# Gathers of 127 partitions, with the last row of every column fetched by SyncE

**Trace summary.** How to read it: one execution, slowest core, us unless ns; L and a number is a source line. 1 busy time by engine, 2 the same in 40 slices (tenths; PEclk the granted TensorE clock), 3 DMA queues, 4 the chain that set the end, 5 groups by cost and what they waited for, 6 DMA issues and landing times.

```text
span 541.7 us, 5935 instructions
## 1 busy us (share of the span) xinstructions
PE 296.3 (55%) x1932; PEld 241.1 (44%) x1932; DVE 192.0 (35%) x668; ACT 236.5 (44%) x755; POOL 394.0 (73%) x425
## 2 busy tenths in 40 slices
PE   0128375472744828267472735629365462686775
PEld 0117264361634717155361624517254361565664
DVE  3016052161704416052251704416062251703652
ACT  0126264271724527164261724527163361723752
POOL 6777777777777777777777777777777777777740
PEclk9997758576676666767576575855768575797897
DMA  6333333333333333333333333333333333332110
GB/s 187 26 27 28 27 26 27 26 28 25 28 28 26 28 27 26 26 28 27 27 27 27 28 27 27 26 27 28 27 27 27 27 26 27 28 25 28 27 21 1
DMA packets 14367, 16.34 MB, mean 30 GB/s; under 512 B 7169, under 2 KB 7425, under 8 KB 14209
## 3 DMA queue, kind: packets, MB, share of 16 engines
q0 software_dynamic: 13312, 13.66, 30.9%
q1 hardware_dynamic: 578, 2.19, 1.2%
q10 hardware_dynamic: 448, 0.14, 0.1%
HBM read 15.95 MB, written 0.01 MB: 29 GB/s over the span
## 4 chain that ended last, share of the span: by engine, by line
POOL 72%; issue 23%; PE 2%; DMA 1%; ACT 1%; DVE 0%; POOLq 0%
POOL gathered L195 72%; PE ps_mlp L429 1%; ACT gram L128 1%; DMA gathered<-in_table,row_idx 1%; DMA raw_idx<-in_x_cat 0%; POOLq L41 0%; PE ps_gram L411 0%; PE ps_mlp L422 0%; PE ps_mlp L437 0%; DVE feats L153 0%; DVE top L333 0%; ACT scores L248 0%; PE ps_trans L380 0%; POOLq L192 0%; DVE wrapped L299 0%
## 5 line engine op out<-in xcount | busy, mean ns | idle before, releaser
L195 POOL DMA_INDIRECT gathered<-in_table,row_idx x416 | 392.9, 944 | 128.0 <-issue 126.5
L380 PE MATMUL ps_trans<-ident,gathered 128*128 128x128 f32 x208 | 48.0, 359 | 196.8 <-DMA gathered<-in_table,row_idx 196.6
L128 ACT COPY gram<-ps_gram 32x56 f32<-32x56 f32 x512 | 132.8, 259 | 36.0 <-PE ps_gram L411 29.1
L128 DVE COPY gram<-ps_gram 32x56 f32<-32x56 f32 x512 | 131.7, 257 | 44.1 <-PE ps_gram L411 36.1
L138 ACT COPY feats<-ps_trans 64x256 f32<-64x256 f32 (+1 forms) x120 | 54.4, 453 | 212.5 <-PE ps_trans L380 211.4
L411 PE MATMUL ps_gram<-feats 64*128 64x128 f32 x1024 | 109.6, 386 | 29.3 <-ACT gram L128 13.3
L380 PEld LDWEIGHTS ps_trans<-ident,gathered 128*128 128x128 f32 x208 | 30.2, 179 | 211.8 <-issue 189.3
L138 DVE COPY feats<-ps_trans 64x256 f32<-64x256 f32 (+1 forms) x120 | 45.8, 382 | 217.0 <-PE ps_trans L380 215.8
L411 PEld LDWEIGHTS ps_gram<-feats 64*128 64x128 f32 x1024 | 99.3, 287 | 41.0 <-DVE gram L128 26.1
L429 PE MATMUL ps_mlp<-gram,wt1p_sb 128*128 128x128 f32 x448 | 79.9, 349 | 15.6 <-DVE gram L128 8.5
L429 PEld LDWEIGHTS ps_mlp<-gram,wt1p_sb 128*128 128x128 f32 x448 | 73.0, 254 | 22.1 <-DVE gram L128 19.0
(11 more groups left out here) (24 smaller groups left out, 47.4 us busy)
## 6 DMA issues: line engine op xcount, KB each, us to landing
gathered<-in_table,row_idx POOLq DMA_INDIRECT x416, 3.3
price_bc<-in_price SPq DMA_DIRECT2D x1, 1024.0 KB, 5.5
wt1p_sb<-in_wt_pairs SPq DMA_DIRECT2D x1, 896.0 KB, 8.1
raw_idx<-in_x_cat SPq DMA_DIRECT2D x1, 195.0 KB, 2.6
w_sb<-in_w ACTq DMA_DIRECT2D x2, 32.0 KB, 4.8
wt1d_sb<-in_wt_dense ACTq DMA_DIRECT2D x1, 64.0 KB, 8.1
raw_idx<-in_x_cat SPq DMA_DIRECT2D x1, 13.0 KB, 1.8
consts_sb<-in_consts ACTq DMA_DIRECT2D x1, 4.5 KB, 2.0
```

Of the source, the lines that this page charges most:

```text
L128: last = copy(gram_to[QUAD * c:QUAD * (c + 1), :, RG * r:RG * (r + 1), :, s], gram_from[r % 2][QUAD * s:QUAD * (s + 1), :, :, s, 0:SLABS, c])
L195: pool.indirect_dma_start(out=gathered[:, at * D:(at + 1) * D], out_offset=None, in_=rows, in_offset=bass.IndirectOffsetOnAxis(ap=row_idx[ ...
L380: last = nc.tensor.transpose(ps_trans[c % 2][:, k * P:(k + 1) * P], gathered[:, t * ROW + f * D:t * ROW + (f + 2) * D], ident[:, :])
```

**Timings so far.**

| what | before |
|---|---|
| time, median of 3 | 542.37 us (542.17 to 542.39) |
| the profiled execution, its time | 543.74 us |
| its span in the profile | 541.7 us |
| GpSimd busy | 394.0 us, 73% of the span |
| ScalarE, VectorE busy | 236.5 us, 192.0 us |
| TensorE matmuls busy | 296.3 us |
| mean busy share of the 16 DMA engines | about 3 tenths in nearly every slice |

**Reference program.**

```python
# x_cat [26, 2048], emb_tables [26, 12500, 64], price [2048]
emb = emb_tables[jnp.arange(26)[:, None], x_cat]            # [26, 2048, 64]
emb = jnp.transpose(emb, (1, 0, 2))
dense_embed = price[:, None] @ Wp + bp                      # [2048, 64]
feats = jnp.concatenate([emb, dense_embed[:, None, :]], axis=1)
gram = jnp.einsum('bid,bjd->bij', feats, feats)
interactions = gram[:, _IU, _JU]                            # 351 pairs
h = jax.nn.relu(dense_embed @ W1 + b1)
dense_out = jax.nn.relu(h @ W2 + b2)
concat = jnp.concatenate([interactions, dense_out], axis=1)
t = jax.nn.relu(concat @ Wt1 + bt1)
out = (t @ Wt2 + bt2)[:, 0]
```

**Modification.** GpSimd's gathers take partitions 0 to 126. SyncE reads the row numbers of partition 127 into registers, a chunk at a time, and issues a plain DMA of one row of 256 bytes for every column, 416 in all. TensorE waits for both before it transposes a chunk.

```diff
+MOST = P - 1
...
+        edge_fetched = [sem(f"edge_fetched{c}") for c in range(len(CHUNKS))]
...
+            for t in range(TILES):
+                sp.wait_ge(rows_made, 1 if t == 0 else 3)
+                for c, (f0, f1) in enumerate(CHUNKS):
+                    if t > 0:
+
+                        sp.wait_ge(edge_fetched[c], 16 * (f1 - f0) * t)
+                    at = t * FIELDS + f0
+                    row_of = [sp.alloc_register(f"row_of_{t}_{f}") for f in range(f0, f1)]
+                    sp.load(row_of, row_idx[MOST:P, at:at + f1 - f0])
+                    for k in range(f1 - f0):
+                        row = sp.snap(row_of[k], min_val=0, max_val=FIELDS * VOCAB - 1, donate=True)
+                        sp.dma_start(gathered[MOST:P, (at + k) * D:(at + k + 1) * D], rows[bass.ds(row, 1), :])\
+                            .then_inc(edge_fetched[c], 16)
+
             sp.wait_ge(score_stored, TILES + 1)
...
                     for f in range(f0, f1):
                         at = t * FIELDS + f
-                        pool.indirect_dma_start(out=gathered[:, at * D:(at + 1) * D], out_offset=None, in_=rows,
-                                                in_offset=bass.IndirectOffsetOnAxis(ap=row_idx[:, at:at + 1], axis=0))\
+                        pool.indirect_dma_start(out=gathered[0:MOST, at * D:(at + 1) * D], out_offset=None, in_=rows,
+                                                in_offset=bass.IndirectOffsetOnAxis(ap=row_idx[0:MOST, at:at + 1], axis=0))\
                             .then_inc(chunk_gathered[c], 16)
...
                 pe.wait_ge(chunk_gathered[c], 16 * (f1 - f0) * (t + 1))
+                pe.wait_ge(edge_fetched[c], 16 * (f1 - f0) * (t + 1))
```

**Predicted.** The prediction took GpSimd's gathers to bound the kernel: 542 us, less 17 for cheaper gathers, plus 4 for the last one's later landing, gave 529 us. The range was 445 to 560 us.

**After the run.** Run time went up by 152.2%.

The changed kernel takes 1367.06 us (median of 10 runs, 1365.32 to 1369.41), the kernel before 542.27 us beside it: a ratio of 2.522, 95% interval 2.519 to 2.526. It is slower by some 825 us.

What follows compares the result with a forecast made beforehand.

Steps and rivals of the forecast that it cites:

- What bounds the kernel: Whole kernel: GpSimd's gathers and the issue gaps between them, 416 times 1.25 us, some 519 us.
- That the gather may go to one engine: Dealing of a gather's 127 rows: not evenly to 16 engines, so one gets a row less, or fewer engines, perhaps one.
- likeliest case: GpSimd's cost of a gather: 40 ns of 944 saved with all rows on one engine, 17 us in all.
- If part of the cost belongs to each engine's share, a gather on one engine saves more: GpSimd's cost of making a gather: fewer engines' shares make it cheaper, by 40 ns of 944, 17 us.
- strongest way to a slower kernel: GpSimd's gathers: one long list no cheaper, only later landing left, 546 us, well above if dearer row by row; slower 0.36.
- A later landing of the last gather: End of the kernel: on one engine landing goes from 3.3 us to some 7 us, plus 4 us.
- SyncE's small DMAs: SyncE's 416 row fetches: stay hidden, with 1.25 us each before they delay a chunk; issuing one took 0.42 us before register load.

**Why the prediction was wrong.**

The forecast was 529 us, and faster; measured are 1367.06 us, 2.52 times the 542.27 us of the kernel before. Its range ended at 560.

**The main cause.** A gather of 127 rows costs GpSimd 2549 ns to make, one of 128 rows 944 ns, 416 times: 668 of the 825 us. The rows are dealt to the largest number of engines, up to 16, that divides them: 16 lists of 8 for 128 rows, one list of 127 for 127, a prime. The packet sizes agree with this for all thirteen numbers of rows that were run. GpSimd's time follows the length of the longest list, 13.4 ns an entry over 827 ns fixed. Shown in three ways: with gathers of 127 rows and without SyncE's fetches the kernel took 1367.25 us; the changed kernel with gathers of 126 rows (14 lists of 9), the row of partition 126 left out, took 564.21 us; and in a kernel with many sizes 122 rows (2 lists of 61) cost 1658 ns where 61 rows (1 list of 61) cost 1659. The packet counts say that the engines without rows get lists of the same length, of 4-byte entries. Whether GpSimd's time goes into making these, no run tells apart from a cost of each step of the longest list.

**The rest of the loss.** 155 us are 48 stalls of some 3.2 us before the eighth gather of each chunk of eight. With twice the room for GpSimd's descriptors (the orders that it writes for the DMA engines) they were gone, and the kernel took 1213.32 us. The forecast had no term for them.

**What bounds the kernel: right.** GpSimd's gathers set the time before (95% of the chain that ended last) and after (98%). What follows the last gather's start takes 19.6 us before (541.7 - 522.12) and 21.4 after (1365.0 - 1343.62).

**That the gather may go to one engine: right.** The forecast argued that 127 rows can't be dealt evenly to 16 engines and took one engine for its likeliest case. The Trainium skill ("DMA: Bandwidth & Descriptors", "Why a DMA increments its semaphore by 16 and not by 1") has it as a rule; the trace after agrees, with 8 data packets of 16 and 15 rows instead of 16 of 8.

**The step that failed: "If part of the cost belongs to each engine's share, a gather on one engine saves more", put at 40 ns.** It had the sign wrong. The 40 ns were an estimate without a working: a cost of each engine's share was to fall away, beside 6.6 ns an entry (944 ns over 144 entries), as if entries were made one after another for all engines. In its place the runs showed a cost of the longest list: 13.4 ns a step, whether one engine has rows or sixteen. A gather of 128 rows needs 9 such steps, one of 127 rows 128. From 9 to 128 steps is 1.6 us more. One trace with a single size could not tell the two readings apart: 944 ns is 144 entries at 6.6 ns or 9 steps on a large fixed cost. The forecast's strongest way to a slower kernel named a list "dearer row by row", but priced only the case in which nothing but the landing changed, 546 us. The range should have held this case.

**A later landing of the last gather: right in kind, its share of the time too large.** A landing in 7 us instead of 3.3 was forecast, and 4 us more at the end. The median landing became 5.5 us; from the last gather's start to its consumer it is 6.16 us instead of 2.80. The end as a whole, from the last gather's start, grew by only 1.8 us.

**SyncE's small DMAs: right.** With them alone beside gathers of 128 rows the kernel took 542.94 us, a ratio of 1.0007 (0.9985 to 1.0029). One took 0.62 us there with its register load, and 0.76 us in the changed kernel, against the 1.25 us that the forecast gave each.

**What to carry to other kernels.**

Choose the rows of an indirect DMA by their divisors: 128 rows cost 944 ns of GpSimd, 120 cost 980, 125 cost 1191, and the primes 101 and 127 cost 2195 and 2549, which is how the divisors up to 16 would have it. Taking rows away from a gather can make it dearer. Where a queue's fixed and variable costs have been seen at one size only, price both readings of that number before you change the size (here 6.6 ns for each of 144 entries, or a price for each of 9 steps), and let the range hold both. Gaps of the same length at regular places in an issuing engine's timeline, with no wait in the program there, point to a resource that fills up: compare the places with its capacity.

**What the runs showed of the hardware that was not expected.**

- By the packet counts the engines that get no rows of a gather aren't left alone: they get lists as long as the longest, with 4-byte entries. At 127 rows this is 144 packets a gather instead of 32, and 16.72 MB on the queue instead of 13.66 for fewer rows.
- GpSimd's cost hardly follows the number of rows: 16 rows (lists of 1) took 840 ns, and 128 rows (lists of 8) 951 in the same kernel.
- With a full descriptor ring GpSimd idled some 3.2 us more than usual, until 0.60 us after the newest gather had landed, in each of 48 gaps, though five of the seven gathers before had landed when the gap began. It shows as idle time put down to "issue", not to a DMA.
